# A selective-scan phase: deeper rings, sums five states behind, and three steps moved in the engines' order

## The chip, the cores and the metric

The kernel runs on one core of a Trainium2 chip. TensorE (PE in the profile) multiplies matrices and writes to PSUM banks, VectorE (DVE) and ScalarE (ACT) read and write SBUF and PSUM, GpSimd (POOL) works on SBUF here, and SyncE (SP) issues the DMAs. Each engine takes its instructions in the order in which they are written and waits on semaphores where the code says so. The metric is the device time of one execution in microseconds, lower is better.

## The reference

Two layers over an input of 8 sequences of 512 tokens with 128 channels: a state-space block, six layers of windowed attention with feed-forward, a second state-space block, and a mixture of experts, each followed by a residual and a layer norm. The change touches the two state-space blocks, which compute, for 256 inner channels and 16 states:

```python
xz = x @ W_in.T;  xc, z = split(xz);  xc = silu(conv4(xc))
dlt, B, C = split(xc @ W_xproj.T)
delta = softplus(dlt @ W_dt.T + b_dt)
h[t] = exp(delta[t] * A) * h[t-1] + delta[t] * B[t] * xc[t]     # per channel and state
y[t] = sum over the 16 states of h[t] * C[t]  +  xc[t] * D
out  = (y * silu(z)) @ W_out.T          # then residual and layer norm
```

## The kernel before

The program is a row of phases: state space (turn 0), attention, a layer norm, state space again (turn 1), experts. In a state-space phase channels lie on the 128 partitions, in two halves c, and the 512 tokens of a sequence along the free dimension. Each engine has a `body(it, q, n0)` per sequence with a loop over the 16 states n; while sequence `it` goes through its states, the preparation of sequence it + 1 and the output of sequence it - 1 are put between the states at fixed places (`if n == 5: ...`). The order is written out by hand and the same for all engines; semaphore counters tie them together.

One state n goes through these steps:

- TensorE: `bank_b` gets row n of B spread over the partitions (a "B pick", L292), `bank_c` row n of C (a "C pick", L297). Every fourth state (n = 3, 7, 11, 15) is "shared": its B pick does not go to `bank_b` but through `bank_c` three states earlier (L301), ahead of which TensorE waits until ScalarE has copied the C row out.
- ScalarE: two decays exp(delta * A), one for each half, into `bank_d[c]` (L420), each waiting for the scan of the state before that used the bank; the copy of the C row to `csb` (L426); after every fourth, the copy of the B row to `bsb` (L431).
- VectorE: the input products `dBx` = u * B (L536) for states that are not shared, then two scans into `h` (L549), one for each half. For shared states GpSimd makes the products instead (`dBp`, L626).
- GpSimd: the output products `hc` = h * C (L645), two per state.
- TensorE again: `accumulate` adds `hc` into `bank_y[c]` by a matmul with the identity (L262), LAG = 3 states later.

`h`, `csb` and `hc` are rings of RING = 4. A sequence's sum for state 0 overwrites `bank_y`, so it waits until VectorE has read the sequence before out of it in `skip_sum` (y = xc * D + sum, L507), which stands after the scans of state 3; the sums of the states 13 to 15 of the sequence before fall into the states 0 to 2. GpSimd then gates y with silu(z) (L633, n == 3). The preparation of the next sequence: convolutions on TensorE in n = 0 to 3 (L226), the z projection in n = 5 (L234), which waits for ScalarE's silu (L358), the projections to B, C and delta in n = 6 to 8, the softplus on ScalarE, VectorE and GpSimd in n = 9 to 13 (`step_size`), and at n == 14 GpSimd's `input_step`, u = delta * xc (L618), without which VectorE can't begin the next sequence. The output of the sequence before: projection in n = 13 (L269), residual, mean and variance in n = 13 to 15, the write of x two states into the next sequence.

Of the kernel before, what the change touches and what calls it, by code (L numbers as in the profile page):

```python
# [16 lines left out]
P = 128  # L17
# [36 lines left out]
def state_space_phase(nc, prefix, signals, turn, xT, x_dram, const, w):  # L54
# [5 lines left out]
    BCR = 96  # L60
    RING = 4
    LAG = RING - 1
    SHARED = 4
# [3 lines left out]
    with ExitStack() as ctx:  # L67
        m = Memory(ctx, nc, prefix)
        w_in = m.sb("w_in", [P, 4 * P])
        w_conv = m.sb("w_conv", [P, TAPS, HALVES, P])  # L70
        diag = m.sb("diag", [P, TAPS, HALVES, P])
        pick = m.sb("pick", [BCR, 2 * NSTATE, P], BF16)
# [26 lines left out]
        h = m.sb("h", [P, RING, HALVES, T])  # L99
        hc = m.sb("hc", [P, RING, HALVES, T])  # L100
        y = m.sb("y", [P, HALVES, T])
# [64 lines left out]
        LAST = SEQS - 1  # L166

        def tokens(q, first=0, size=T):
            return bass.ds(q * T + first, size)
# [39 lines left out]
        def _(pe):  # L209
            def spread_taps():  # L210

                pe.wait_ge(diag_ready.sem, turn + 1)
                for c in range(HALVES):
                    mm = pe.matmul(bank_w[c][:, :], const["mean"][:, :], diag[:, :, c, :], start=True, stop=True)
                mm.then_inc(taps_ps.sem, 1)

            def convolve(it, q, c, j):

                s = TAPS - 1 - j
                if j == TAPS - 1:  # L220
                    if c == 0 and cen_ready.positive(it, -2):
                        pe.wait_ge(cen_ready.sem, cen_ready.at(it, -2))
                    if c == 1 and x_written.positive(it, -2):
                        pe.wait_ge(x_written.sem, x_written.at(it, -2))
                bank = bank_w[1 - c]
                mm = pe.matmul(bank[:, s:], w_conv[:, j, c, :], xT[:, tokens(q, 0, T - s)],  # L226
                               start=(s == 0), stop=(j == 0), skip_group_check=True)
                if j == 0:
                    mm.then_inc(conv_ps.sem, 1)
# [26 lines left out]
            def accumulate(it, n):  # L256
                for c in range(HALVES):
                    k = n * HALVES + c
                    if n == 0 and y_ready.positive(it, c - 1):
                        pe.wait_ge(y_ready.sem, y_ready.at(it, c - 1))  # L260
                    pe.wait_ge(hc_ready.sem, hc_ready.at(it, k + 1))
                    pe.matmul(bank_y[c][:, :], const["ident"][:, :], hc[:, n % RING, c, :],  # L262
                              start=(n == 0), stop=(n == NSTATE - 1)).then_inc(hc_used.sem, 1)
# [19 lines left out]
            def body(it, q, n0):  # L283
# [3 lines left out]
                for n in range(NSTATE):  # L287
# [7 lines left out]
                    if c_copied.positive(it, i):  # L295
                        pe.wait_ge(c_copied.sem, c_copied.at(it, i))
                    pe.matmul(bank_c[:, :], pick[:, NSTATE + n, :], bc[:, par, :],  # L297
                              start=True, stop=True).then_inc(c_ready.sem, 1)
                    if shared(n + AHEAD):
                        pe.wait_ge(c_copied.sem, c_copied.at(it, i + 1))  # L300
                        pe.matmul(bank_c[:, :], pick[:, n + AHEAD, :], bc[:, par, :],  # L301
                                  start=True, stop=True).then_inc(c_ready.sem, 1)
                    if n >= LAG:
# [16 lines left out]
                    if n0 >= 1:  # L320
                        if n == 13:
                            project_out(it - 1, clamped.at(it + 1, 2) if more else 2 * (BASE + SEQS))
                        if n == 14:
                            mean(it - 1)
                        if n == 15:
                            variance(it - 1)

            pe.wait_ge(loaded.sem, 16 * N_LOADS * (turn + 1))
# [22 lines left out]
        def _(act):  # L351
# [61 lines left out]
            def body(it, q, n0):  # L413
                par = n0 % 2
                act.wait_ge(delta_ready.sem, delta_ready.at(it, 2))
                for n in range(NSTATE):
                    for c in range(HALVES):
                        if h_ready.positive(it, 2 * n - 1 + c):
                            act.wait_ge(h_ready.sem, h_ready.at(it, 2 * n - 1 + c))
                        act.activation(bank_d[c][:, :], delta[:, par, c, :], ACT.Exp,  # L420
                                       scale=decay[:, c, n:n + 1]).then_inc(dA_ready.sem, 1)
                    i = copy_index(n)
                    act.wait_ge(c_ready.sem, c_ready.at(it, i + 1))
                    if hc_ready.positive(it, 2 * (n - RING) + 2):
                        act.wait_ge(hc_ready.sem, hc_ready.at(it, 2 * (n - RING) + 2))
                    act.activation(csb[:, n % RING, :], bank_c[:, :], ACT.Copy).then_inc(c_copied.sem, 1)  # L426
                    if shared(n + AHEAD):
                        act.wait_ge(c_ready.sem, c_ready.at(it, i + 2))
                        if dBp_ready.positive(it, 2 * (n // SHARED)):
                            act.wait_ge(dBp_ready.sem, dBp_ready.at(it, 2 * (n // SHARED)))  # L430
                        act.activation(bsb[:, :], bank_c[:, :], ACT.Copy).then_inc(c_copied.sem, 1)  # L431
                    if n0 < LAST:
# [42 lines left out]
        def _(ve):  # L475
# [49 lines left out]
            def body(it, q, n0):  # L525
                par = n0 % 2
                ve.wait_ge(u_ready.sem, u_ready.at(it, 2))
                for n in range(NSTATE):
                    if not shared(n):
                        o = own_index(n)  # L530
                        before = n - 2 if n % SHARED == 2 else n - 3
                        for c in range(HALVES):
                            ve.wait_ge(b_ready.sem, b_ready.at(it, o + 1))
                            if h_ready.positive(it, 2 * before + c + 1):
                                ve.wait_ge(h_ready.sem, h_ready.at(it, 2 * before + c + 1))
                            ve.tensor_tensor(dBx[:, o % 2, c, :], u[:, par, c, :], bank_b[:, :],  # L536
                                             ALU.mult).then_inc(dBx_ready.sem, 1)
                    for c in range(HALVES):
                        k = n * HALVES + c
# [11 lines left out]
                    if n0 >= 2 and n == 1:  # L551
                        write_x(it - 2, q - 2)
                    if n0 >= 1 and n == LAG:
                        skip_sum(it - 1, 1 - par)
                    if n0 < LAST:
# [17 lines left out]
            for j in range(TAPS):  # L573
                for c in range(HALVES):
                    op = ve.tensor_scalar(diag[:, j, c, :], const["ident"][:, :], chan[:, c, j:j + 1], float(P),
                                          ALU.mult, ALU.mult)
# [23 lines left out]
        def _(pool):  # L600
# [34 lines left out]
            def body(it, q, n0):  # L635
                par = n0 % 2
                for n in range(NSTATE):
                    if shared(n + 2):
                        input_products(it, par, n + 2)
                    for c in range(HALVES):  # L640
                        pool.wait_ge(c_copied.sem, c_copied.at(it, copy_index(n) + 1))
                        pool.wait_ge(h_ready.sem, h_ready.at(it, n * HALVES + c + 1))
                        if hc_used.positive(it, 2 * (n - RING) + c + 1):
                            pool.wait_ge(hc_used.sem, hc_used.at(it, 2 * (n - RING) + c + 1))
                        pool.tensor_tensor(hc[:, n % RING, c, :], h[:, n % RING, c, :], csb[:, n % RING, :],  # L645
                                           ALU.mult).then_inc(hc_ready.sem, 1)
                    if n == LAG and n0 >= 1:
                        gate(it - 1, 1 - par)
                    if n0 < LAST:
                        if n == 12:  # L650
                            step_size(it + 1, 1 - par, 0)
                        if n == 13:
                            step_size(it + 1, 1 - par, 1)
                        if n == 14:
                            input_step(it + 1, 1 - par)

# [1342 lines left out]
```

## Time and profile before

| | us |
|---|---|
| three runs, median (lowest to highest) | 5616.74 (5608.30 to 5619.32) |
| the profiled execution, its own time | 5614.01 |
| its span, first to last instruction | 5612.1 |
| PE busy over the span | 5032.5 (90%) |
| DVE busy | 4228.8 (75%) |
| POOL busy | 3942.2 (70%) |
| ACT busy | 3587.7 (64%) |

The busy times are of the whole program, most of which is the attention phase. The state-space phases lie at about 12 to 653 us and 4640 to 5274 us of the span. Times of a row count from the span's start.

### The profile page before, as it was taken

What the parts mean: (1) busy time and instruction counts of PE and PEld (TensorE: products, weight loads), DVE (VectorE), ACT (ScalarE), POOL (GpSimd) and SP (SyncE); (2) the same over time, 40 slices, a digit from 0 to 9 for tenths busy, and PEclk for the clock granted to TensorE, in tenths of its full rate; (3) what the DMA queues carried; (4) which work ended last, traced back from release to release, by engine and by line L of the source; (5) the groups of instructions that cost most, each with busy time, mean ns of one, the idle gap of its engine ahead of it and who ended that gap; (6) DMA issues with size and microseconds to landing.
All of it is one profiled execution on the core that took longest, in us unless ns stands there. A gap on an engine that the chain in (4) does not pass through costs nothing. (4 is left out here: it accounts for less than half of the span.)

```text
span 5612.1 us, 115070 instructions
## 1 busy us (share of the span) xinstructions
PE 5032.5 (90%) x35572; PEld 2620.9 (47%) x35572; DVE 4228.8 (75%) x7371; ACT 3587.7 (64%) x6073; POOL 3942.2 (70%) x3460
## 2 busy tenths in 40 slices
PE   6777699999999999999999999999999966777798
PEld 2323255555555555555555555555555522332243
DVE  5777577877787778777878787878787835777666
ACT  5666467677766776777667766776677645666333
POOL 5777677777777777777777777777777715877400
PEclk8999899999999999999999999999999978999899
DMA  0000233334333443334333443334333300000000
GB/s 25 1 1 0 64 97 98 96 99 111 99 96 95 109 105 96 95 98 112 101 95 97 109 106 95 97 97 114 99 97 97 99 18 11 1 1 0 19 6 9
DMA packets 288616, 401.74 MB, mean 72 GB/s; under 512 B 99673, under 2 KB 107341, under 8 KB 288021
## 3 DMA queue, kind: packets, MB, share of 16 engines
q1 hardware_dynamic: 288468, 400.27, 28.3%
q14 instruction: 116, 0.94, 0.1%
q8 instruction: 32, 0.52, 0.0%
HBM read 24.72 MB, written 2.10 MB: 5 GB/s over the span
## 5 line engine op out<-in xcount | busy, mean ns | idle before, releaser
L1436 POOL TENSOR_TENSOR at_qn<-at_t,at_rn 128x512 f32<-128x512 f32 x768 | 961.4, 1273 | 575.9 <-ACT at_rn L1171 410.4
L1179 ACT ACTIVATE at_pr<-at_sc 128x384 f32<-128x384 f32 x768 | 396.3, 516 | 660.7 <-DVE at_sc L1306 660.2
L1302 DVE TENSOR_REDUCE at_mx<-at_bank_s 128x4 f32<-128x384 f32 x768 | 424.9, 553 | 510.8 <-PE at_bank_s L1006 509.4
L1006 PEld LDWEIGHTS at_bank_s<-at_qk 64*64 64x64 f32 x12288 | 530.7, 133 | 581.0 <-issue 581.0
L645 POOL TENSOR_TENSOR s_hc<-s_h,s_csb 128x512 f32<-128x512 f32 x512 | 637.0, 1268 | 234.1 <-DVE s_h L549 208.0
L1443 POOL TENSOR_TENSOR at_pr<-at_pr,at_rden 128x384 f32<-128x384 f32 x768 | 634.9, 827 | 219.4 <-DVE at_rden L1325 218.8
L1006 PE MATMUL at_bank_s<-at_qk 64*64 64x96 f32 x12288 | 676.0, 249 | 0.0
L262 PE MATMUL s_bank_y<-s_hc,ident 128*128 128x512 f32 x1024 | 543.6, 658 | 56.7 <-DVE s_y L507 56.7
L1417 POOL TENSOR_TENSOR at_sq<-at_sq 128x512 f32<-128x512 f32 x384 | 487.4, 1269 | 96.0 <-ACT at_sq L1161 96.0
L1016 PEld LDWEIGHTS at_bank_t<-ident,at_pr 128*96 128x96 f32 x3072 | 346.1, 126 | 405.1 <-issue 383.4
L1320 DVE TENSOR_REDUCE at_den<-at_pr 128x4 f32<-128x384 f32 x768 | 422.1, 550 | 142.9 <-ACT at_pr L1179 134.9
L1034 PE MATMUL at_bank_o<-at_pT,at_vals 96*64 96x64 f32 x12288 | 527.3, 228 | 1.8 <-ACT at_pT L1186 1.2
L1016 PE MATMUL at_bank_t<-ident,at_pr 128*96 128x128 f32 x3072 | 469.3, 275 | 45.1 <-POOL at_pr L1443 45.1
L1186 ACT ACTIVATE at_pT<-at_bank_t 96x512 f32<-96x512 f32 x768 | 449.8, 586 | 75.2 <-PE at_bank_t L1016 75.1
L420 ACT ACTIVATE s_bank_d<-s_delta,s_decay 128x512 f32<-128x512 f32 x512 | 346.2, 688 | 236.0 <-DVE s_h L549 221.6
L1424 POOL TENSOR_TENSOR at_t<-at_t 128x512 f32<-128x512 f32 x384 | 487.7, 1270 | 0.0
L1422 POOL TENSOR_TENSOR at_t<-at_t 128x512 f32<-128x512 f32 x384 | 487.2, 1269 | 0.0
L1034 PEld LDWEIGHTS at_bank_o<-at_pT,at_vals 96*64 96x64 f32 x12288 | 422.7, 137 | 95.9 <-issue 10.8
L549 DVE TENSOR_TENSOR_SCAN s_h<-s_bank_d,s_dBx 128x512 f32<-128x512 f32 x384 | 447.5, 1206 | 19.9 <-ACT s_bank_d L420 19.5
L1315 DVE COPY at_bank_s<-at_mask 128x384 f32<-128x384 f32 x768 | 430.7, 561 | 39.8 <-DMA at_mask<-in_at_mask 13.3
L1306 DVE TENSOR_TENSOR at_sc<-at_bank_s,at_mx 128x384 f32<-128x384 f32 x768 | 427.9, 557 | 30.6
L967 PE MATMUL at_bank_b<-at_xs,at_w_qk 128*128 128x512 f32 x768 | 406.0, 610 | 14.6 <-DMA at_w_qk<-in_at_w_qkv 8.2
(189 smaller groups left out, 9703.4 us busy)
## 6 DMA issues: line engine op xcount, KB each, us to landing
at_qk<-at_qn SPq DMA_DIRECT2D x1536, 128.0 KB, 2.4
at_vals<-at_vtok SPq DMA_DIRECT2D x384, 192.0 KB, 2.5
at_vals<-at_vtok SPq DMA_DIRECT2D x384, 128.0 KB, 2.5
at_vals<-at_vtok SPq DMA_DIRECT2D x288, 64.0 KB, 2.1
at_xs<-xT SPq DMA_DIRECT2D x48, 128.0 KB, 2.3
at_w_qk<-in_at_w_qkv SPq DMA_DIRECT2D x96, 64.0 KB, 2.1
at_fs<-xT SPq DMA_DIRECT2D x48, 128.0 KB, 2.2
at_xs<-xT SPq DMA_DIRECT2D x48, 127.8 KB, 2.4
```

Source lines behind the costliest of these rows:

```text
L262: pe.matmul(bank_y[c][:, :], const["ident"][:, :], hc[:, n % RING, c, :], start=(n == 0), stop=(n == NSTATE - 1)).then_inc(hc_used.sem, 1)
L549: ve.tensor_tensor_scan(h[:, n % RING, c, :], bank_d[c][:, :], src, 0.0, ALU.mult, ALU.add).then_inc(h_ready.sem, 1)
L645: pool.tensor_tensor(hc[:, n % RING, c, :], h[:, n % RING, c, :], csb[:, n % RING, :], ALU.mult).then_inc(hc_ready.sem, 1)
L1006: mm = pe.matmul(bank_s[f][rows, i * KB:(i + 1) * KB], qk[rows, r, u, 0, LOOK + c:LOOK + c + QB], qk[rows, r, u, 1, c:c + KB], start=False ...
L1016: mm = pe.transpose(bank_t[0:KB, i * P:(i + 1) * P], pr[:, f, i * KB:(i + 1) * KB], const["ident"][:, :])
L1034: mm = pe.matmul(bank_o[a * HD:(a + 1) * HD, k * QB:(k + 1) * QB], vals[:, k, c:c + HD], pT[:, f, i * P + a * QB:i * P + (a + 1) * QB], st ...
L1186: act.activation(pT[:, f, :], bank_t[0:KB, :], ACT.Copy).then_inc(pt_copied.sem, 1)
L1417: pool.tensor_tensor(sq[:, 0, :], sq[:, 0, :], sq[:, 1, :], ALU.add).then_inc(sqadd_ready.sem, 1)
L1422: pool.tensor_tensor(t[:, j, 0, :], t[:, j, 0, :], t[:, j, 1, :], ALU.subtract).then_inc(joined.sem, 1)
L1424: pool.tensor_tensor(t[:, j, 2, :], t[:, j, 2, :], t[:, j, 3, :], ALU.add).then_inc(joined.sem, 1)
L1436: pool.tensor_tensor(qn[:, j, half, :], t[:, j, 2 * half, :], rn[:, :], ALU.mult)\
L1443: pool.tensor_tensor(p3, p3, rden[:, f, :].unsqueeze(2).to_broadcast([P, HALF, KB]), ALU.mult)\
```

## The change

- `h` and `csb` become rings of eight; `hc` stays a ring of four (SUMS = 4).
- The sums run LAG = 5 states behind instead of 3. With it, the sum of state 0 moves from TensorE's step 3 to step 5, and GpSimd's gating from n == 3 to n == 5.
- The shared B pick moves to the end of TensorE's step (after sums, convolutions and projections); ScalarE copies it out in the next state, after that state's two decays and before its C copy.
- VectorE's `skip_sum` stands between the products and the scans of state 5.
- GpSimd's `input_step` stands ahead of the output products of state 14 instead of behind them.
- The scaled diagonals used once at the start lie in the first buffer of `hc` instead of a tile of their own, and the first convolution of a half waits for `clamped` of the sequence before.

```diff
-    RING = 4
-    LAG = RING - 1
+    RING = 8
+    SUMS = 4
+    LAG = 5
...
-        hc = m.sb("hc", [P, RING, HALVES, T])
+        hc = m.sb("hc", [P, SUMS, HALVES, T])
...
             def convolve(it, q, c, j):
                 s = TAPS - 1 - j
                 if j == TAPS - 1:
+                    if clamped.positive(it, 0):
+                        pe.wait_ge(clamped.sem, clamped.at(it, 0))
...
                     pe.matmul(bank_c[:, :], pick[:, NSTATE + n, :], bc[:, par, :],
                               start=True, stop=True).then_inc(c_ready.sem, 1)
-                    if shared(n + AHEAD):
-                        pe.wait_ge(c_copied.sem, c_copied.at(it, i + 1))
-                        pe.matmul(bank_c[:, :], pick[:, n + AHEAD, :], bc[:, par, :],
-                                  start=True, stop=True).then_inc(c_ready.sem, 1)
                     if n >= LAG:
                         accumulate(it, n - LAG)
...
                         if n == 15:
                             variance(it - 1)
+                    if shared(n + AHEAD):
+                        pe.wait_ge(c_copied.sem, c_copied.at(it, i + 1))
+                        pe.matmul(bank_c[:, :], pick[:, n + AHEAD, :], bc[:, par, :],
+                                  start=True, stop=True).then_inc(c_ready.sem, 1)
...
                         act.activation(bank_d[c][:, :], delta[:, par, c, :], ACT.Exp,
                                        scale=decay[:, c, n:n + 1]).then_inc(dA_ready.sem, 1)
+                    if n >= 1 and shared(n - 1 + AHEAD):
+                        act.wait_ge(c_ready.sem, c_ready.at(it, copy_index(n)))
+                        if dBp_ready.positive(it, 2 * (n // SHARED)):
+                            act.wait_ge(dBp_ready.sem, dBp_ready.at(it, 2 * (n // SHARED)))
+                        act.activation(bsb[:, :], bank_c[:, :], ACT.Copy).then_inc(c_copied.sem, 1)
                     i = copy_index(n)
...
                     act.activation(csb[:, n % RING, :], bank_c[:, :], ACT.Copy).then_inc(c_copied.sem, 1)
-                    if shared(n + AHEAD):
-                        act.wait_ge(c_ready.sem, c_ready.at(it, i + 2))
-                        if dBp_ready.positive(it, 2 * (n // SHARED)):
-                            act.wait_ge(dBp_ready.sem, dBp_ready.at(it, 2 * (n // SHARED)))
-                        act.activation(bsb[:, :], bank_c[:, :], ACT.Copy).then_inc(c_copied.sem, 1)
...
+                    if n0 >= 1 and n == LAG:
+                        skip_sum(it - 1, 1 - par)
                     for c in range(HALVES):
                         k = n * HALVES + c
                         ve.wait_ge(dA_ready.sem, dA_ready.at(it, k + 1))
...
-                    if n0 >= 1 and n == LAG:
-                        skip_sum(it - 1, 1 - par)
...
+                    if n == 14 and n0 < LAST:
+                        input_step(it + 1, 1 - par)
                     for c in range(HALVES):
                         pool.wait_ge(c_copied.sem, c_copied.at(it, copy_index(n) + 1))
                         pool.wait_ge(h_ready.sem, h_ready.at(it, n * HALVES + c + 1))
-                        if hc_used.positive(it, 2 * (n - RING) + c + 1):
-                            pool.wait_ge(hc_used.sem, hc_used.at(it, 2 * (n - RING) + c + 1))
+                        if hc_used.positive(it, 2 * (n - SUMS) + c + 1):
+                            pool.wait_ge(hc_used.sem, hc_used.at(it, 2 * (n - SUMS) + c + 1))
...
-                        if n == 14:
-                            input_step(it + 1, 1 - par)
```

## Rows read from the trace of the kernel before

**Rows 1.** Windows, the twelve middle sequences: stretch, its length, busy us by engine.

```profile
119.09:572.53 453.44, 354.61 (x818) 138.89 (x816) 347.38 (x401) 282.08 (x456) 355.93 (x289) 0.92 0.00 1
4744.35:5195.03 450.68, 350.45 (x818) 137.86 (x816) 347.58 (x401) 281.72 (x456) 355.92 (x289) 0.94 0.00 1
```

**Rows 2.** Windows, one middle sequence: PE, PEld, DVE, ACT, POOL busy, granted clock.

```profile
4893.81:4916.88 23.07, 17.48 (x41) 6.99 (x40) 17.95 (x21) 8.87 (x14) 18.00 (x15) 0.93 0.00 1
4916.88:4927.31 10.43, 8.73 (x22) 3.43 (x21) 7.03 (x9) 9.21 (x13) 7.40 (x7) 1.00 0.00 0
4927.31:4934.15 6.84, 4.51 (x12) 1.38 (x12) 6.51 (x8) 4.74 (x10) 5.00 (x5) 1.00 0.00 0
4934.15:4952.07 17.92, 12.18 (x29) 4.72 (x29) 14.75 (x19) 14.36 (x26) 12.43 (x11) 0.92 0.01 2
4952.07:4968.87 16.80, 13.77 (x34) 5.71 (x33) 11.74 (x15) 9.44 (x17) 16.56 (x15) 0.91 0.01 3
```

**Rows 3.** Timeline of VectorE, same sequence: start, us, what, gap and its releaser.

```profile
4893.81 1.28 DVE L536 TENSOR_TENSOR s_dBx<-s_u,s_bank_b 128x512 f32<-128x512 f32 x2 [4.65 <-POOL s_u L618]
4895.01 2.33 DVE L549 TENSOR_TENSOR_SCAN s_h<-s_bank_d,s_dBx 128x512 f32<-128x512 f32 x2
4897.26 1.26 DVE L536 TENSOR_TENSOR s_dBx<-s_u,s_bank_b 128x512 f32<-128x512 f32 x2
...
4906.94 1.38 DVE L507 SCALAR_TENSOR_TENSOR s_y<-s_xc,s_chan,s_bank_y 128x512 f32<-128x512 f32 x2
4913.43 1.29 DVE L536 TENSOR_TENSOR s_dBx<-s_u,s_bank_b 128x512 f32<-128x512 f32 x2 [5.11 <-PE s_bank_b L292]
...
4925.06 2.34 DVE L549 TENSOR_TENSOR_SCAN s_h<-s_bank_d,s_dBx 128x512 f32<-128x512 f32 x2 [1.29 <-ACT s_bank_d L420]
...
4937.27 1.28 DVE L536 TENSOR_TENSOR s_dBx<-s_u,s_bank_b 128x512 f32<-128x512 f32 x2 [2.40 <-PE s_bank_b L292]
```

**Rows 4.** Timeline of TensorE, same sequence.

```profile
4897.31 1.87 PE L226 MATMUL s_bank_w<-xT,s_w_conv 128*128 x4
...
4899.46 1.88 PE L262 MATMUL s_bank_y<-s_hc,ident 128*128 128x512 f32 x4
...
4907.79 3.42 PE L262 MATMUL s_bank_y<-s_hc,ident 128*128 128x512 f32 x4 [4.19 <-DVE s_y L507]
...
4913.01 0.38 PE L292 MATMUL s_bank_b<-s_bc,s_pick 96*128 96x512 bf16 x1
...
4920.26 1.98 PE L234 MATMUL s_bank_w<-xT,s_w_in 128*128 x4 [1.70 <-ACT s_xc L358]
...
4949.77 0.61 PE L301 MATMUL s_bank_c<-s_bc,s_pick 96*128 96x512 bf16 x1 [3.86 <-ACT s_csb L426]
...
4953.08 0.38 PE L292 MATMUL s_bank_b<-s_bc,s_pick 96*128 96x512 bf16 x1
```

**Rows 5.** Windows, four us after TensorE's wait for the skip step; granted clock 0.57.

```profile
4908.00:4912.00 4.00, 4.00 (x6) 1.62 (x6) 0.32 (x1) 0.00 (x0) 3.21 (x3) 0.57 0.00 0
```

**Rows 6.** Timeline of TensorE, the same place in a sequence of the first phase.

```profile
283.83 3.78 PE L262 MATMUL s_bank_y<-s_hc,ident 128*128 128x512 f32 x4 [4.19 <-DVE s_y L507]
...
290.38 0.38 PE L292 MATMUL s_bank_b<-s_bc,s_pick 96*128 96x512 bf16 x1
```

**Rows 7.** Timeline of GpSimd, same sequence as rows 2.

```profile
4951.11 2.50 POOL L645 TENSOR_TENSOR s_hc<-s_h,s_csb 128x512 f32<-128x512 f32 x2 [2.83 <-ACT s_bsb L431]
...
4963.72 2.49 POOL L645 TENSOR_TENSOR s_hc<-s_h,s_csb 128x512 f32<-128x512 f32 x2
```

**Rows 8.** Timeline of ScalarE, same sequence.

```profile
4917.00 0.69 ACT L420 ACTIVATE s_bank_d<-s_delta,s_decay 128x512 f32<-128x512 f32 x1 [0.42 <-DVE s_h L549]
4917.62 0.58 ACT L426 ACTIVATE s_csb<-s_bank_c 128x512 f32<-128x512 f32 x1
...
4949.14 0.57 ACT L426 ACTIVATE s_csb<-s_bank_c 128x512 f32<-128x512 f32 x1
```

**Rows 9.** The states tile `s_h`, whole run: waits of its writers for the output products.

```profile
  DVE s_h L549: 2.1, 8
```

More of the change, by code:

```diff
@@ L70, in state_space_phase @@
         w_conv = m.sb("w_conv", [P, TAPS, HALVES, P])
-        diag = m.sb("diag", [P, TAPS, HALVES, P])
         pick = m.sb("pick", [BCR, 2 * NSTATE, P], BF16)
@@ L166, in state_space_phase, with diag @@
         LAST = SEQS - 1
+        def diag(c):
+            return hc[:, 0, c, :]
         def tokens(q, first=0, size=T):
@@ L213, in spread_taps @@
                 for c in range(HALVES):
-                    mm = pe.matmul(bank_w[c][:, :], const["mean"][:, :], diag[:, :, c, :], start=True, stop=True)
+                    mm = pe.matmul(bank_w[c][:, :], const["mean"][:, :], diag(c), start=True, stop=True)
                 mm.then_inc(taps_ps.sem, 1)
@@ L261, in accumulate @@
                     pe.wait_ge(hc_ready.sem, hc_ready.at(it, k + 1))
-                    pe.matmul(bank_y[c][:, :], const["ident"][:, :], hc[:, n % RING, c, :],
+                    pe.matmul(bank_y[c][:, :], const["ident"][:, :], hc[:, n % SUMS, c, :],
                               start=(n == 0), stop=(n == NSTATE - 1)).then_inc(hc_used.sem, 1)
@@ L574, in _ @@
                 for c in range(HALVES):
-                    op = ve.tensor_scalar(diag[:, j, c, :], const["ident"][:, :], chan[:, c, j:j + 1], float(P),
+                    op = ve.tensor_scalar(diag(c)[:, j * P:(j + 1) * P], const["ident"][:, :], chan[:, c, j:j + 1], float(P),
                                           ALU.mult, ALU.mult)
@@ L642, in body @@
                         pool.wait_ge(h_ready.sem, h_ready.at(it, n * HALVES + c + 1))
-                        if hc_used.positive(it, 2 * (n - RING) + c + 1):
-                            pool.wait_ge(hc_used.sem, hc_used.at(it, 2 * (n - RING) + c + 1))
-                        pool.tensor_tensor(hc[:, n % RING, c, :], h[:, n % RING, c, :], csb[:, n % RING, :],
+                        if hc_used.positive(it, 2 * (n - SUMS) + c + 1):
+                            pool.wait_ge(hc_used.sem, hc_used.at(it, 2 * (n - SUMS) + c + 1))
+                        pool.tensor_tensor(hc[:, n % SUMS, c, :], h[:, n % RING, c, :], csb[:, n % RING, :],
                                            ALU.mult).then_inc(hc_ready.sem, 1)
```

## The prediction

> **What bounds the kernel now.** The change touches only the two state-space phases, so I read those. The windows come first: the twelve middle sequences (sequences 1 to 6 of each phase) take 453.44 + 450.68 = 904.12 us, 75.34 us each [rows 1]. One of them, 75.06 us long, is cut into five stretches [rows 2]. Three marks are used below: D, where VectorE begins the input products of state 0; e(n), the end of state n's two scans; T = e(12), where the two clamps follow. The reader is to see that nothing is full: GpSimd, the busiest, works 59.4 us of the 75.06 (its five entries added), VectorE 58.0. So it is a chain of waits that sets the pace, handed from engine to engine. Second, VectorE's own order of time [rows 3]: its long gaps are 4.65 us at D (for u from GpSimd), 5.11 us ahead of dBx(4), and 2.40 us ahead of dBx(9). Third, TensorE's order of time [rows 4] says why: the sum of state 0 stands still for 4.19 us, waiting for the skip step that VectorE does only after the scans of state 3, and b(4), the B pick that dBx(4) needs, is queued behind that sum and the convolution. Once resumed, it runs slowly: 3.42 us for the pair of sums that takes 1.88 us at 4899.46 [rows 4], with a granted clock of 0.57 in that stretch [rows 5]; work of the same kind at 283.83 us came still later [rows 6]. Fourth, GpSimd [rows 7] and ScalarE [rows 8], for what u and the copies wait for.
>
> **The change part by part.** Intervals used: a state with its own B pick (products, two scans) 4897.26 - 4893.81 = 3.45 us, the scan pair 2.25 of it [rows 3]; on TensorE a pair of convolutions with the two picks behind it 4899.46 - 4897.31 = 2.15, which I split into 1.71 for a pair, of convolutions or of sums, and 0.22 for a pick [rows 4]; a pick's start to VectorE's start 4913.43 - 4913.01 = 0.42 [rows 3, 4].
>
> *The skip step moves to state 5, the sums to five states behind.* The 4.19 us wait at step 3 goes, and with it the gap of 5.11 us. The sum of state 0 now runs in step 5 and waits for the skip there.
>
> *The shared B pick moves.* This is the part that I weigh most. ScalarE now copies the B row only after both decays of state n (n = 1, 5, 9, 13), the second of which starts 0.12 us after e(n-1), the next operation 0.62 us later [rows 8]. A copy's start releases TensorE 0.63 us later (4949.14 to 4949.77) [rows 4, 8]. So C(n) starts at e(n-1) + 1.4 and everything behind it on TensorE is pinned there: the sums, the extra work of that step, and the next b(n+1). Before, the same pin sat one state earlier, at steps 0, 4, 8, 12, where step 0 was covered by VectorE's wait for u, and 4 and 12 had no extra work. Now it falls on steps 1 (convolution), 5 (z projection), 9 (nothing), 13 (output projection).
>
> *The sums' ring stays four deep while they run five behind.* GpSimd's product of state n overwrites that of state n-4, whose sum is in TensorE's step n+1. So the product of state 12 waits for C(13) and the sum of state 8.
>
> In the five stretches:
>
> 1. T to D, 16.80 us. GpSimd's product of state 12 started at 4951.11, 0.96 us before T, and D came 17.76 us after it [rows 2, 7]. New: C(13) at T + 1.4, the first half-sum a pick (0.22) and half a pair (0.86) later, plus 0.2 to be seen: T + 2.7 at full clock, T + 3.8 if the pick and the sum run at half. The input step u now goes ahead of the products of state 14, which saves one GpSimd pair, 2.49 us [rows 7]. D = T + 2.7 + 17.76 - 2.49 = 18.0, or 19.1; at half clock the second half-sum holds GpSimd up to 0.5 more, 19.6. TensorE waits in this place for two things in a row, so I take 19.3: +2.5.
> 2. D to e(4), 23.07 us. C(1) at D + 3.45 + 1.4 = 4.85. Then three steps of pick, sums and convolution (3.64 each) and b(2) stand ahead of b(4): 4.85 + 10.92 + 0.22 = 16.0; dBx(4) at 16.4, e(4) at D + 19.9. dBx(2) waits up to 2.0 us on the way (b(2) seen at 8.9, VectorE through state 1 at 6.9). A late clock adds 1.4 (3.31 us for one pick and one pair, 4949.77 to 4953.08 [rows 4]) to 3.1 (6.55 us for two pairs [rows 6]). TensorE has waited over 5 us with one pick between, so I take 22.0: -1.1.
> 3. e(4) to e(6), 10.43 us. C(5) at +1.4. The z projection waits for ScalarE's silu: from its C copy (C(5) + 0.42) to z 4920.26 - 4917.62 = 2.64, from z to the scan of state 6 4.80 [rows 3, 4, 8]: 1.4 + 0.42 + 2.64 + 4.80 + 2.25 = 11.5. The skip, 1.38, is hidden in this. If the clock is low, the sum of state 0 (which starts 1.2 + 0.85 after e(4)) ends at 2.05 + 3.42 = 5.5 and z follows it: 13.0, up to 13.9 if z itself runs at half. I take 12.3: +1.9.
> 4. e(6) to e(8), 6.84: unchanged.
> 5. e(8) to T, 17.92. b(9) no longer stands behind a pick that waits for ScalarE, but still behind the join of the parts: dBx(9) some 0.7 earlier, of which ScalarE's magnitudes, at their old place behind C(9), leave 0.4: 17.5. Low clock: +1.4. I take 17.9: 0.
>
> Sum: 19.3 + 22.0 + 12.3 + 6.84 + 17.9 = 78.3, or 3.0 over the mean of 75.34; twelve times, 36 us. The first sequence of each phase has no skip wait to win back, so stretches 1 and 3 and the pin at dBx(2) stand alone: about 5 each, 10. The last has no projections to hold up and I take it at 0.
>
> *The rings of eight.* Scans waited for the products' ring 2.1 us in the whole run [rows 9]; I take that as the gain. The Trainium skill ("Perfetto Trace Analysis", Identifying Performance Opportunities) says that a gap that comes again and again on the engine that should be full can mean too few buffers. By that rule alone the doubled rings would close GpSimd's gaps (priced below, D). GpSimd's gaps are 75.06 - 59.4 = 15.7 us per sequence [rows 2]; that only 2.1 us in the run are waits for a ring speaks against it.
>
> *The taps' diagonal in the sums' buffer, the clamp wait on TensorE:* same operations, and a wait for something a sequence old; 0, at most the 0.4 us of a pick.
>
> Total: 36 + 10 - 2 = +44 on the profiled execution's own 5614.0: 5658 us (the median of the runs shown, 5616.7, lies 2.7 above it).
>
> **Rivals.** (A) *Faster: TensorE keeps its full clock through the new gaps.* Then 18.0 + 19.9 + 11.5 + 6.84 + 17.5 = 73.7, -1.6 twelve times, -20 in all with the small rest: 5594. It decides where the late clock costs less than 1.6 us per sequence, that is, at most one of the three gaps. Against it: gaps of 3.86 and 4.19 us ended in slow work [rows 4]; the new ones are of 2.7 to 3.3 us, two of them with another gap right before; for it: after z's gap of 1.70 the four matmuls took 1.98. Chance 0.13. (B) *The gains and losses cancel:* stretches 1 and 3 lose little more than the skip wait gave, 75.3 per sequence, 5614 within 0.2%, 11 us, which is also about what a measurement can tell from no change. Chance 0.11. (C) *Every new gap ends at half clock and stays there long:* 19.6 + 23.0 + 13.9 + 6.84 + 18.9 = 82.2, +83 and +14 for the first two: 5711. Chance 0.18. (D) *The rings were the limit after all,* and with them doubled GpSimd runs full: 59.4 per sequence [rows 2], 15.9 less twelve times, -191 us, 5423. This is the Trainium skill's rule on recurring gaps, named above. Chance 0.02; the 2.1 us of [rows 9] leave no more.
>
> **How the numbers follow.** My own forecast, between A and C: 0.56, with 5636 to 5690 as its own range. Faster: A and D, 0.15; same: B, 0.11; slower: mine and C, 0.74. Leaving out D, the lower part of A and the upper part of C gives 5596 to 5705.
>
> **What would show it.** Right: no gap before dBx(4) of the old size, but one before dBx(2) of 1.4 to 4 us that ends with a B pick; GpSimd's product of state 12 (and 0, 4, 8) released by TensorE's sum; T to D longer than 16.8 though u is made a pair earlier; TensorE's waits at the C pick of steps 1, 5, 9, 13 instead of the shared B pick. Wrong: if those C picks start long before e(n-1) + 1.4, if GpSimd's products start with the scans as before, or if the granted clock stays at 1.00 across steps 13 and 1.

## The result and the profile after

The changed kernel takes 5789.05 us (median of four runs, 5785.07 to 5794.65) against 5616.67 us before: 1.031 times as long, 95% interval 1.0292 to 1.0328. That is 172.4 us slower, where +44 was forecast, and above the range. The direction was right and the size was not.

The profiled execution spans 5783.3 us. The first reading is again the twelve middle sequences. Windows of the changed kernel over both phases (the columns are those of [rows 2]: the stretch and its length, busy us of PE, of PEld, which is TensorE's loading of weights, of DVE, ACT and POOL, and the granted clock; the last two are the DMA's share and its GB/s):

```profile
123.53:649.89 526.36, 389.74 (x812) 150.60 (x812) 348.02 (x401) 281.65 (x456) 356.19 (x289) 0.83 0.00 0
4833.90:5360.32 526.42, 389.82 (x812) 151.73 (x812) 348.08 (x401) 281.70 (x456) 356.20 (x289) 0.83 0.00 1
```

Together 1052.78 us against 904.12 [rows 1]: +148.7, of the 172. VectorE, ScalarE and GpSimd do the same work in the same busy time; only TensorE's busy time grew, and its granted clock went from 0.92 and 0.94 to 0.83. What was added is waiting, and slower matmuls after it. The first sequence of each phase went from 67.90 to 74.75 us and from 67.81 to 74.89 (D to D), +14 for both. The stretches that hold the last sequence of a phase (from its D to the next phase's first D, and to the end of the span) grew by 5.1 and 5.9 us.

One middle sequence (88.74 us), cut at the same marks as [rows 2], here in the order D, e(4), e(6), e(8), T, next D:

```profile
5008.74:5030.90 22.16, 16.59 (x37) 7.01 (x37) 16.76 (x20) 9.32 (x15) 16.87 (x14) 0.85 0.00 1
5030.90:5051.40 20.50, 13.68 (x21) 5.30 (x22) 8.35 (x11) 9.15 (x14) 10.11 (x9) 0.69 0.00 0
5051.40:5059.52 8.12, 7.31 (x16) 2.16 (x14) 6.61 (x8) 5.14 (x9) 4.98 (x4) 0.94 0.00 0
5059.52:5077.94 18.42, 12.48 (x28) 4.73 (x28) 14.76 (x19) 14.77 (x25) 12.37 (x10) 0.86 0.01 2
5077.94:5097.48 19.54, 16.00 (x35) 6.58 (x35) 11.66 (x16) 8.73 (x15) 15.09 (x13) 0.87 0.01 3
```

The five stretches, forecast against measured:

| stretch | before | forecast | after |
|---|---|---|---|
| T to D | 16.80 | 19.3 | 19.54 |
| D to e(4) | 23.07 | 22.0 | 22.16 |
| e(4) to e(6) | 10.43 | 12.3 | **20.50** |
| e(6) to e(8) | 6.84 | 6.84 | 8.12 |
| e(8) to T | 17.92 | 17.9 | 18.42 |

Four of five came within 1.3 us. The third missed by 8.2 us here, and it lies between 19.4 and 20.9 us in all twelve middle sequences. In the first sequence of a phase, which has no sequence before it to gate, the same stretch takes 11.96 us (first phase). Where the time went is seen on ScalarE, in the timeline of that stretch:

```profile
5034.91 1.26 ACT L364 ACTIVATE s_xc<-s_bank_w,s_chan 128x512 f32<-128x512 f32 x2
5045.88 1.08 ACT L370 ACTIVATE s_zs<-s_bank_w 128x512 f32<-128x512 f32 x2 [9.71 <-POOL s_yz L639]
...
5048.27 1.30 ACT L426 ACTIVATE s_bank_d<-s_delta,s_decay 128x512 f32<-128x512 f32 x2
```

ScalarE stands still for 9.71 us ahead of silu(z). It wants to write one of the two `zs` buffers, which hold silu(z) of a sequence in turn, and the last reader of that buffer is GpSimd's gate (L639), which moved from state 3 to state 5 with LAG. Behind it on ScalarE stand the decays of state 6 and with them the scans. GpSimd's timeline says why the gate is so late:

```profile
5015.97 1.26 POOL L653 TENSOR_TENSOR s_hc<-s_h,s_csb 128x512 f32<-128x512 f32 x1 [2.55 <-PE s_bank_y L268]
...
5035.16 1.27 POOL L653 TENSOR_TENSOR s_hc<-s_h,s_csb 128x512 f32<-128x512 f32 x1 [4.05 <-PE s_bank_y L268]
...
5038.09 2.49 POOL L632 TENSOR_TENSOR s_dBp<-s_u,s_bsb 128x512 f32<-128x512 f32 x2
5040.92 2.48 POOL L653 TENSOR_TENSOR s_hc<-s_h,s_csb 128x512 f32<-128x512 f32 x2 [0.35 <-PE s_bank_y L268]
5043.36 2.48 POOL L639 TENSOR_TENSOR s_yz<-s_y,s_zs 128x512 f32<-128x512 f32 x2
...
5081.77 1.27 POOL L653 TENSOR_TENSOR s_hc<-s_h,s_csb 128x512 f32<-128x512 f32 x1 [4.22 <-PE s_bank_y L268]
```

Read from below: the gate (5043.36) follows the products of state 5, these wait for a sum, ahead of them stand the shared input products and the products of state 4, and these waited 4.05 us for TensorE's sum of state 0, whose `hc` buffer they overwrite. TensorE in the same sequence:

```profile
5013.57 0.61 PE L303 MATMUL s_bank_c<-s_bc,s_pick 96*128 96x512 bf16 x1 [3.10 <-ACT s_bsb L432]
5013.98 3.62 PE L268 MATMUL s_bank_y<-s_hc,ident 128*128 128x512 f32 x4
...
5032.27 0.61 PE L303 MATMUL s_bank_c<-s_bc,s_pick 96*128 96x512 bf16 x1 [2.50 <-ACT s_bsb L432]
5032.94 3.77 PE L268 MATMUL s_bank_y<-s_hc,ident 128*128 128x512 f32 x4
...
5047.01 3.73 PE L246 MATMUL s_bank_w<-s_xc,s_w_bc 128*96 128x512 f32 x4 [5.38 <-ACT s_zs L370]
...
5062.51 0.57 PE L303 MATMUL s_bank_c<-s_bc,s_pick 96*128 96x512 bf16 x1 [0.55 <-ACT s_bsb L432]
...
5079.31 0.61 PE L303 MATMUL s_bank_c<-s_bc,s_pick 96*128 96x512 bf16 x1 [3.06 <-ACT s_bsb L432]
5079.71 3.56 PE L268 MATMUL s_bank_y<-s_hc,ident 128*128 128x512 f32 x4
```

Its C picks of steps 1, 5 and 13 wait for ScalarE's copy of the shared B row, and each is followed by a pair of sums at 3.56 to 3.77 us where 1.88 is the fast one [rows 4]. The C pick of step 9 waits only 0.55 us, and the pair behind it takes 3.44 us as well. The long wait of 4.19 us for the skip step [rows 4] is gone, as the change says, but 5.38 us for silu(z) stands in step 6. VectorE shows the sum of it; compare with [rows 3]:

```profile
5008.74 1.28 DVE L542 TENSOR_TENSOR s_dBx<-s_u,s_bank_b 128x512 f32<-128x512 f32 x2 [5.37 <-POOL s_u L624]
...
5019.93 1.28 DVE L542 TENSOR_TENSOR s_dBx<-s_u,s_bank_b 128x512 f32<-128x512 f32 x2 [3.65 <-PE s_bank_b L298]
...
5027.44 1.28 DVE L542 TENSOR_TENSOR s_dBx<-s_u,s_bank_b 128x512 f32<-128x512 f32 x2 [1.75 <-PE s_bank_b L298]
...
5049.15 2.34 DVE L557 TENSOR_TENSOR_SCAN s_h<-s_bank_d,s_dBx 128x512 f32<-128x512 f32 x2 [8.13 <-ACT s_bank_d L426]
```

The gap ahead of dBx(4) shrank from 5.11 to 1.75 us, one of 3.65 ahead of dBx(2) is new, and the scan of state 6 waits 8.13 instead of 1.29. Over the whole run, the waits that count (who waits for whom: us in total, times, longest):

```profile
POOL s_hc L653 <- PE s_bank_y L268: 370.1, 155, 7.0
...
PE s_bank_c L303 <- ACT s_bsb L432: 148.6, 64, 3.1
...
ACT s_zs L370 <- POOL s_yz L639: 113.3, 12, 9.7
```

Three suspects follow, and the experiments part them: the gate's new place (silu(z) held 12 times, 113.3 us), the products' ring of four with sums five behind (GpSimd held 155 times, 370.1 us), and the shared B pick's new place (64 times, 148.6 us).

### The profile page after: what moved, and what is told of

It is laid out like the page before. It is cut to its first block and busy times, and to the rows that moved or that the text cites. A ratio compares the mean times of both kernels' runs of the same rounds, so it can differ in the third digit from the quotient of the medians.

```text
span 5783.3 us, 115099 instructions
## 1 busy us (share of the span) xinstructions
PE 5124.4 (89%) x35572; PEld 2651.1 (46%) x35572; DVE 4231.9 (73%) x7371; ACT 3588.3 (62%) x6073; POOL 3942.9 (68%) x3460
## 5 line engine op out<-in xcount | busy, mean ns | idle before, releaser
L653 POOL TENSOR_TENSOR s_hc<-s_h,s_csb 128x512 f32<-128x512 f32 x512 | 637.5, 1266 | 400.9 <-PE s_bank_y L268 370.1
L268 PE MATMUL s_bank_y<-s_hc,ident 128*128 128x512 f32 x1024 | 586.2, 704 | 0.5
L542 DVE TENSOR_TENSOR s_dBx<-s_u,s_bank_b 128x512 f32<-128x512 f32 x384 | 245.3, 680 | 262.3 <-PE s_bank_b L298 174.5
```

Of the source, the lines that this page charges most:

```text
L268: pe.matmul(bank_y[c][:, :], const["ident"][:, :], hc[:, n % SUMS, c, :], start=(n == 0), stop=(n == NSTATE - 1)).then_inc(hc_used.sem, 1)
L653: pool.tensor_tensor(hc[:, n % SUMS, c, :], h[:, n % RING, c, :], csb[:, n % RING, :], ALU.mult).then_inc(hc_ready.sem, 1)
```

## The experiments

Each edit starts from the changed kernel, where it doesn't say that it starts from the kernel before.

**The gate ahead of the products of state 4** (changed kernel):

```diff
+                    if n == LAG - 1 and n0 >= 1:
+                        gate(it - 1, 1 - par)
                     for c in range(HALVES):
                         pool.wait_ge(c_copied.sem, c_copied.at(it, copy_index(n) + 1))
...
-                    if n == LAG and n0 >= 1:
-                        gate(it - 1, 1 - par)
```

> The changed kernel with GpSimd's gate of the sequence before put ahead of the output products of state 4 instead of behind those of state 5. Theory G (the time that the prediction left out is ScalarE's wait for the gate, since the z activation writes the buffer that the gate still reads; 9.7 us in the sequence at 5008.74 us): the wait goes, e(4) to e(6) falls from 20.5 to about 12.5 us and e(6) to e(8) from 8.1 to about 6.9, some 9 us in twelve sequences, 5789 to about 5680 (5660 to 5700). Rival P (the stretch is long because TensorE is pinned to the C pick of step 5 and runs at half clock there): the z projection stays where it is, and the time stays above 5760.

Measured: 5707.49 us (5706.65 to 5711.24), ratio 1.017 [1.0154, 1.0185], 81.6 us less than the changed kernel. The gate theory held on place and sign, though the time lies just above its range. ScalarE now waits for TensorE's z projection alone, 2.35 us, so some 7.4 of the 9.71 us were the gate's; the third stretch is 13.67 us, 6.8 less. ScalarE, TensorE's z projection, and the windows:

```profile
4987.86 0.60 ACT L370 ACTIVATE s_zs<-s_bank_w 128x512 f32<-128x512 f32 x1 [2.35 <-PE s_bank_w L240]
```

```profile
4985.85 2.98 PE L240 MATMUL s_bank_w<-xT,s_w_in 128*128 x4
```

```profile
4980.24:4993.91 13.67, 12.23 (x23) 5.00 (x24) 8.35 (x11) 9.82 (x14) 10.15 (x9) 0.75 0.00 0
```

The granted clock is 0.75 here, and for a low clock the prediction gave "13.0, up to 13.9". Its own terms add to less: 5.5 + 4.80 + 2.25 = 12.55, and some 13.45 if z runs at half. The rows have z 5.61 us after e(4), slow at 2.98, and e(6) 8.06 after that. So with the gate out of the way the working of stretch 3 comes out at its slow end, 0.2 us above its terms.

**The gate's delay alone, on the kernel before:**

```diff
-                    if n == LAG and n0 >= 1:
+                    if n == LAG + 2 and n0 >= 1:
                         gate(it - 1, 1 - par)
```

> The kernel before with one thing changed: GpSimd's gate stands behind the output products of state 5 instead of state 3; the skip step, the sums and the picks stay. Theory G (the gate's place alone costs, since ScalarE's z activation waits for it): ScalarE waits some 4 us for the gate in state 5, VectorE's scan of state 6 comes as much later, twelve to thirteen times, about +50 us: 5665 (5645 to 5690). Rival (the gate hurts only together with the late skip step): within 10 us of 5617.

Measured: 5673.95 us (5672.19 to 5679.4), ratio 1.0102 [1.0084, 1.012], as expected. The same wait appears, twelve times, in a kernel where nothing else has changed; with it, the third stretch of one middle sequence:

```profile
ACT s_zs L364 <- POOL s_yz L633: 60.4, 12, 5.1
```

```profile
4964.32:4978.76 14.44, 9.04 (x22) 3.36 (x21) 7.05 (x10) 8.99 (x13) 9.83 (x9) 1.00 0.00 0
```

The run loses 60.3 us against the executions of the kernel before made beside it (5613.63). That the wait's 60.4 us come so near is in part chance, as silu(z) also waits 10.9 us less for z than before (3.0 for 13.9). The stretch takes 14.44 us for 10.43 [rows 2] at a granted clock of 1.00 in both, so these 4.0 us owe nothing to a slower TensorE. The wait is 5 us and not 9.7: here GpSimd waits for sums 0.7 us in the whole run, so the products ahead of the gate are not late.

**The shared B pick back at its old place**, on TensorE and ScalarE (changed kernel):

```diff
+                    if shared(n + AHEAD):
+                        pe.wait_ge(c_copied.sem, c_copied.at(it, i + 1))
+                        pe.matmul(bank_c[:, :], pick[:, n + AHEAD, :], bc[:, par, :],
+                                  start=True, stop=True).then_inc(c_ready.sem, 1)
                     if n >= LAG:
                         accumulate(it, n - LAG)
...
-                    if shared(n + AHEAD):
-                        pe.wait_ge(c_copied.sem, c_copied.at(it, i + 1))
-                        pe.matmul(bank_c[:, :], pick[:, n + AHEAD, :], bc[:, par, :],
...
```

> The changed kernel with the shared B pick back at its old place, on TensorE and on ScalarE; all else as changed. Theory (the moved pick pins TensorE to the end of state n-1 in steps 1, 5, 9, 13): D to e(4) falls from 22.2 to about 18 us, T to D from 19.5 to about 15.5, since the product of state 12 no longer waits for a C pick behind ScalarE's copy of the B row; e(4) to e(6) stays near 20 because of the gate. About -8 us in fourteen sequences, 5675 (5650 to 5710). Rival (the pick's place costs little, the sums' ring of four at five states behind is what holds GpSimd): T to D stays above 18 and the time above 5740.

Measured: 5751.23 us (5748.93 to 5753.49), ratio 1.0244 [1.0229, 1.026]. The theory missed by 76 us, and the conditions of its rival hold: T to D stays at 19.12 us, because the ring ties GpSimd to TensorE wherever the pick stands (the deeper ring below shows this). The pick's place is still worth 37.8 us. Now it is the product of state 11 that waits, for a sum queued behind the shared pick of step 12. The windows, GpSimd, then TensorE:

```profile
5054.88:5074.00 19.12, 13.46 (x32) 5.62 (x31) 11.75 (x16) 8.06 (x14) 17.58 (x15) 0.86 0.01 2
```

```profile
5055.05 1.27 POOL L653 TENSOR_TENSOR s_hc<-s_h,s_csb 128x512 f32<-128x512 f32 x1 [3.92 <-DVE s_h L557]
5056.75 1.27 POOL L653 TENSOR_TENSOR s_hc<-s_h,s_csb 128x512 f32<-128x512 f32 x1 [0.44 <-PE s_bank_y L268]
```

```profile
5052.59 0.61 PE L307 MATMUL s_bank_c<-s_bc,s_pick 96*128 96x512 bf16 x1 [3.86 <-ACT s_csb L432]
5052.98 3.62 PE L268 MATMUL s_bank_y<-s_hc,ident 128*128 128x512 f32 x4
```

The profile puts the 3.92 us ahead of the first half down to VectorE, but the scans of state 11 had ended by 5049.64. The first half of the pair of sums, due at about 5054.8, is what fits the start at 5055.05; for the second half the profile names the sum.

**Both, the gate early and the pick back** (changed kernel, edits as above):

> The changed kernel with the gate ahead of the products of state 4 and the shared B pick at its old place, the products' ring left at four. Alone the gate gave 82 us and the pick 38. If the three causes add, this is 5789 - 82 - 38 = 5669 (5655 to 5685). If the ring of four with sums five behind is what ties GpSimd to TensorE and hides the pick, the pick adds less than 20 to the gate: 5690 to 5708. The time can't come to the kernel before, 5617, by either theory, since the ring stays.

Measured: 5661.20 us (5657.31 to 5665.31), ratio 1.0081 [1.0067, 1.0094]. The two gains add, and a little more: 81.6 and 37.8 alone, 127.9 together. 47 us over the kernel before remain, with the ring still in place. The third stretch shows where part of the pick's price lay once the gate was early, 10.82 us at a granted clock of 1.00 where it was 13.67 at 0.75:

```profile
4948.26:4959.08 10.82, 8.81 (x23) 3.81 (x23) 8.36 (x11) 9.22 (x13) 10.21 (x10) 1.00 0.00 0
```

**The products' ring eight deep** (changed kernel; states and C rows go back to four to make room):

```diff
-    RING = 8
-    SUMS = 4
+    RING = 4
+    SUMS = 8
```

> The changed kernel with a ring of eight for the sums' products and rings of four for the states and the C rows. Theory (GpSimd was held by TensorE's sums because the products' ring stayed at four while the sums run five behind): the product of state 12 starts with its scan again, T to D falls from 19.5 to about 14.7 us; the gate comes earlier too, e(4) to e(6) from 20.5 to about 14.5: about -11 us in fourteen sequences, 5635 (5605 to 5680). Rival (the C pick behind ScalarE's copy of the B row is what holds GpSimd): T to D stays above 18 us and the time above 5700.

Measured: 5631.03 us (5625.65 to 5635.62), ratio 1.0027 [1.0017, 1.0037]: 158.0 us less than the changed kernel, the largest gain of the three single edits, from two numbers. The rings that went back to four cost little: 5.0 us of waits for them in the whole run. The edit takes GpSimd's 370.1 us of waits for sums away (it waits for VectorE's scans instead, 212.1 us for 19.2), and with them more than half of the gate's delay. That wait, and T to D in the sequence from 4755.01:

```profile
ACT s_zs L370 <- POOL s_yz L639: 46.8, 12, 4.0
```

```profile
4815.95:4830.81 14.86, 12.45 (x27) 5.35 (x28) 11.66 (x16) 7.33 (x12) 14.70 (x13) 0.80 0.00 0
```

14.86 us is below the 16.80 of before: u made a pair earlier does shorten this stretch.

**The ring of eight for the products and the gate at the top of step 5**, pick left at the end of the step:

```diff
-    RING = 8
-    SUMS = 4
+    RING = 4
+    SUMS = 8
...
+                    if n == LAG and n0 >= 1:
+                        gate(it - 1, 1 - par)
                     if shared(n + 2):
                         input_products(it, par, n + 2)
```

> The changed kernel with a ring of eight for the products (four for states and C rows) and GpSimd's gate at the top of step 5, the shared B pick left at the end of TensorE's step. It stands between the kernel with the ring alone (5631) and the one with all three edits (5573), so it parts the 58 us between those into gate and pick. Theory: the gate is most of it, as silu of z waited 46.8 us in all for it in the ring's run, and the pick's new place costs the small rest: 5580 to 5595. Rival 1, the pick costs nothing once the sums are off the path: 5573 within 6. Rival 2, the pick is the dear part, since it pins TensorE to ScalarE's copies in steps 1, 5 and 13: 5605 or more, with the wait of silu for the gate gone all the same.

Measured: 5596.24 us (5588.06 to 5598.63), ratio 0.9966 [0.9954, 0.9978]. The gate gives 34.8 of the 58 us and the pick is left with 23.2; the theory's range ended 1.2 us too low, and neither rival holds.

**All three undone** (the kernel above with the pick back at its old place):

> The changed kernel with three things mended: the products' ring of eight (states and C rows four), the shared B pick at its old place on both engines, the gate ahead of the shared products of state 5. What stays of the change: sums five behind, the skip step in state 5, the input step ahead of the products of state 14. Theory (these three are where the loss came from, and the rest of the change takes away the skip wait and part of the wait for u): T to D 14.7, D to e(4) 17 to 20, e(4) to e(6) 11, e(6) to T 24.8 to 26.3: 67.5 to 72, or -3 to -8 us in fourteen sequences: 5505 to 5575. Rival (the waits return in another place, as with the input step alone): within 1% of 5617.

Measured: 5573.06 us (5572.25 to 5577.51), ratio 0.9923 [0.9906, 0.9941], the fastest kernel of the study. The time lies in the theory's range and within the rival's 1% as well, so it does not choose between them. Windows of one of its middle sequences, cut at the same marks:

```profile
4941.24:4962.88 21.64, 19.87 (x47) 8.38 (x47) 16.77 (x20) 11.55 (x19) 17.36 (x15) 0.92 0.00 1
4962.88:4973.70 10.82, 8.77 (x22) 3.81 (x23) 8.35 (x11) 9.22 (x13) 9.89 (x9) 1.00 0.00 2
...
4998.46:5012.81 14.35, 12.73 (x30) 4.95 (x28) 11.75 (x16) 7.90 (x14) 14.10 (x13) 0.90 0.00 1
```

Against [rows 2] two stretches are shorter, D to e(4) by 1.4 and T to D by 2.5, the third is 0.4 longer, and the two left out are the same. This sequence is the slowest of the twelve in D to e(4); the others take 18.7 to 19.8 us there, as the theory had it, for instance:

```profile
4797.30:4816.61 19.31, 18.17 (x47) 7.79 (x47) 16.76 (x19) 11.01 (x18) 17.81 (x15) 1.00 0.01 1
```

In five of the twelve, the one from 4797.30 among them, e(8) to T takes some 21.6 us at a granted clock of 0.66, which is the rival's point: part of the gain is lost in another place.

**The same with u behind the products of state 14 again:**

```diff
-                    if n == 14 and n0 < LAST:
-                        input_step(it + 1, 1 - par)
...
+                        if n == 14:
+                            input_step(it + 1, 1 - par)
```

> As all_three, with the input step at its old place behind the products of state 14. Theory: T to D 16.8, but VectorE's wait for u then covers the B pick of step 0, so the time lies within 15 us of all_three. Rival (u is what sets the pace once the skip wait is gone): some 30 us above all_three.

Measured: 5583.81 us (5577.42 to 5586.01), ratio 0.994 [0.9921, 0.9958]; by the medians 10.8 us above the kernel with u early, within the 15 us of the theory; the two intervals overlap, so a gain from u's place is not shown. In the sequence from 4800.32, T to D is 16.82 us again, as before. What is left of the change in this kernel (sums five behind, the skip step moved, a deep ring, the gate kept early) is 0.6% faster than the kernel before. In this sequence the gain lies in D to e(4), while e(8) to T is 1.6 longer:

```profile
4800.32:4817.31 16.99, 16.20 (x43) 6.65 (x41) 16.66 (x20) 9.10 (x15) 15.46 (x13) 1.00 0.01 1
```

16.99 where [rows 2] has 23.07, with the clock at 1.00: the 4.19 us wait for the skip step is gone and no slow sums follow it. With u early this stretch took 18.7 to 19.8 us, so most of what u saves in T to D is spent again in D to e(4).

**u earlier alone, on the kernel before:**

```diff
+                    if n == 14 and n0 < LAST:
+                        input_step(it + 1, 1 - par)
                     for c in range(HALVES):
                         pool.wait_ge(c_copied.sem, c_copied.at(it, copy_index(n) + 1))
...
-                        if n == 14:
-                            input_step(it + 1, 1 - par)
```

> The kernel before with one part of the change: GpSimd's input step ahead of the output products of state 14. Theory: D comes one GpSimd pair earlier, T to D 16.8 to about 14.4 us, fourteen times, -34 us: 5583 (5570 to 5595). Rival (the products of state 14, now later, hold back the shared products of state 3 or the sums by as much): within 10 us of 5617.

Measured: 5617.43 us (5611.48 to 5627.02), ratio 1.0007 [0.9997, 1.0016]. The theory missed, and the time is its rival's. T to D did fall by 2.1 us, to 14.7, but the rest of the sequence grew by as much. VectorE, one sequence:

```profile
4889.15 1.29 DVE L536 TENSOR_TENSOR s_dBx<-s_u,s_bank_b 128x512 f32<-128x512 f32 x2 [0.97 <-POOL s_u L618]
4893.67 1.28 DVE L536 TENSOR_TENSOR s_dBx<-s_u,s_bank_b 128x512 f32<-128x512 f32 x2 [0.98 <-PE s_bank_b L292]
...
4935.19 1.29 DVE L536 TENSOR_TENSOR s_dBx<-s_u,s_bank_b 128x512 f32<-128x512 f32 x2 [3.88 <-PE s_bank_b L292]
```

dBx(1) has a gap of 0.98 us that was not there (the wait for u had covered the B pick queued on TensorE), and dBx(9) waits 3.88 instead of 2.40 [rows 3]. Both gaps end with a B pick on TensorE, so what took the gain back is not the later products of state 14 that the rival named.

**Rings of eight alone, on the kernel before:** RING = 8 for states and C rows, the products' ring and LAG left as they were, the diagonals in the products' buffer as in the change.

> The kernel before with one part of the change: rings of eight for the states and the C rows, the diagonal in the sums' buffer, nothing else. Theory (scans waited for that ring 2.1 us in the whole run): -2 us, 5610 to 5620. Rival (too few buffers make the recurring gaps): several us per sequence, down to 5423.

Measured: 5618.57 us (5608.08 to 5626.4), ratio 1.0005 [0.9996, 1.0014]. No difference that can be measured; rival D fell.

The combinations side by side (us, medians; the gate "early" is ahead of state 4's products with the ring of four, at the top of step 5 with the ring of eight):

| products' ring | gate | pick at the end of the step | pick at its old place |
|---|---|---|---|
| 4 | n == 5 | 5789.05 (the change) | 5751.23 |
| 4 | early | 5707.49 | 5661.20 |
| 8 | n == 5 | 5631.03 | not run |
| 8 | early | 5596.24 | 5573.06 |

The pick costs 38 and 46 us with the ring of four, 23 with eight. The gate costs 82 and 90 with four, 35 with eight. The ring costs 158 with the late gate, 111 and 88 with the early one. The parts overlap, so no sum of single numbers is "the" split.

## Why the prediction was wrong

**The step that failed** is stretch 3, "I take 12.3: +1.9". Its working takes "from its C copy to z 2.64, from z to the scan of state 6 4.80" over from the trace of before. In that trace silu(z) never waited for the gate, because the gate stood at state 3, so the wait could not be seen in any row; it had to be read from the code, where the gate is bound to `n == LAG` and silu waits for it before it writes `zs`. The prediction followed LAG to TensorE's sums and to the skip step but not to this third step that moved with it. The gating's move is in the list of the change, but no term of the sum carries it: it was priced at nothing. Of the 128 us between forecast and result this stretch holds about 95 (its mean over the twelve sequences is 20.2). The runs put 82 us on that alone, when it is undone, and 60 us, when it is added alone to the kernel before.

**Stretch 4, "unchanged",** is 1.28 us longer; with the gate early it is 6.84 again (5000.75 - 4993.91). The four matmuls behind silu(z) take 3.73 us after the wait of 5.38, where the kernel with the gate early has no such wait.

**Stretch 1 was right in size, and its chain of waits stands in the rows.** The pick of C(13) was put at T + 1.4, the release of the product of state 12 at T + 3.8 if the clock is low, D at 19.3; the rows have 5079.31 (T + 1.37), 5081.77 (T + 3.83) and 19.54. What I had not seen is which of the two waits in a row matters. With the pick undone the stretch stays at 19.12; with the ring deepened it is 14.86. The ring is the cause, and not the pick's move, which the prediction weighed most; the same dependence at states 0, 4 and 8 reaches further than the T to D stretch in which it was priced: at state 4 it carries the gate along.

**Stretch 2** was right, with the slow clock that it chose between 19.9 and 23 us (0.85 granted): 22.16 for 22.0, a gap of 3.65 ahead of dBx(2) for "1.4 to 4 us", none of the old size ahead of dBx(4). **Stretch 5** missed by 0.5.

**The rings,** -2 us forecast, are not to be told from nothing. (The 2.1 us of [rows 9] are waits of the scans for a slot of the ring of states, which the prediction calls the products' ring.) The Trainium skill ("Perfetto Trace Analysis", Identifying Performance Opportunities) says that a gap that keeps repeating on the engine that should be full can mean too few buffers. On the kernel before it was weighed at 0.02, and deeper rings changed nothing there. In the changed kernel it fits, for another ring: GpSimd's 155 waits for TensorE's sums went with the products' ring of eight, and 158 us with them.

**The first sequences** cost 7 each, not 5, and the stretches of the last ones, taken at 0, grew by 5.1 and 5.9. **Of the rivals,** C had the sign and came nearest, 5711, but at 0.18 and for another reason: it needed every gap to end slowly, and no slow clock in it reached 20.5 us in stretch 3.

Not settled: how much of the low clock is cause and how much consequence. The clock of the third stretch is 0.69 in the changed kernel, 0.75 with the gate early, and 1.00 with the pick back as well (with the products' ring of eight it is 0.86 or 0.87 in half of the sequences). So the prices of edits to the changed kernel contain both; the 4.0 us per sequence of the gate's delay on the kernel before are waiting alone.

## What to carry to other kernels

When a constant such as a lag moves, list every step tied to it on every engine, and for each buffer that such a step reads, who writes it next: a late reader of a double buffer holds up its writer, and the trace of before can't show that wait. A ring's depth counts against the distance to its consumer: with four buffers and sums five states behind, the producer at state n waits for the consumer's step n + 1, while with eight buffers it waits for step n - 3. Time saved at one place may be spent at the next wait: the earlier u shortened T to D by about 2 us and gave nothing that could be measured alone, and with the sums off the path a gain is not shown either (10.8 us by the medians, with intervals that overlap).

## What was not expected of the hardware

The same gap on TensorE was followed by fast matmuls in one kernel and slow ones in another. At the shared B pick of step 8 TensorE waits 2.33 us, both in the kernel before and in the one with only u earlier. Before, then u earlier:

```profile
4932.89 0.39 PE L301 MATMUL s_bank_c<-s_bc,s_pick 96*128 96x512 bf16 x1 [2.33 <-ACT s_csb L426]
4933.12 1.88 PE L262 MATMUL s_bank_y<-s_hc,ident 128*128 128x512 f32 x4
```

```profile
4929.32 0.61 PE L301 MATMUL s_bank_c<-s_bc,s_pick 96*128 96x512 bf16 x1 [2.33 <-ACT s_csb L426]
4929.73 3.19 PE L262 MATMUL s_bank_y<-s_hc,ident 128*128 128x512 f32 x4
```

The 20 us ahead hold almost the same TensorE work in both: 4.31, 3.30, 5.00 and 5.00 against 4.31, 3.30, 5.00 and 4.99 us busy in four stretches of 5 us. Yet the next 5 us, with the gap in them, have a granted clock of 1.00 before and 0.69 with u earlier. The pick and the pair take 1.49 us longer, which is about the 1.48 us by which dBx(9) is later. So a gap's length in the trace of before did not tell what would follow the same gap in another kernel: one pair of sums took 1.88 us where the clock was at 2.4 GHz, and up to 3.77, twice as long, in the slow places (1.2 GHz is half). What decides between them here stays open. It is also open why the middle sequences come to so even a length in the kernel before (74.3 to 76.5 us, one of 78.2), with u earlier (74.6 to 75.8, one of 77.9) and after the change (85.5 to 88.8).
